# A three-part decoder block: layer norms of the chain on ScalarE, weighted values with the head innermost, k ahead of q in the first batch

## What was changed

The normalisations of the chain move from GpSimd to ScalarE. GpSimd computed (x - mean) * rstd; ScalarE computes rstd * x + shift, and VectorE computes shift = -mean * rstd in one more operation behind the Newton steps. `flat` holds its values with the head innermost instead of the dimension, so the ScalarE copy writes it with a stride, and the normalisation of the weighted values reads and writes it head by head. In the first batch k is projected ahead of q, and VectorE takes the low parts of k and q ahead of the Newton steps of the other three batches instead of behind them. The steps at which the chain's links and the other items are placed are redrawn. The number of steps, the order of the score groups and all matmuls stay.

```diff
@@ -82,39 +82,39 @@
 
 
 
-WEIGHTS_AT = (5, 13, 12, 16, 17, 21)
-
-TURN_AT = ((0, 0), (0, 0), (1, 1))
+WEIGHTS_AT = (4, 13, 12, 16, 16, 21)
+
+TURN_AT = ((0, 0), (1, 1), (1, 0))
 Q1_AT = (2, 9, 18)
 K1_AT = (5, 10, 17)
-V1_AT = (7, 14, 25)
-K2_AT = (19, 29, 34, 42)
-V2_AT = (23, 31, 37, 43)
+V1_AT = (7, 14, 23)
+K2_AT = (19, 29, 34, 40)
+V2_AT = (22, 31, 37, 43)
 PAD_AT = {
-    (0, 1): (3, 7),
-    (0, 2): (13, 15),
+    (0, 1): (4, 7),
+    (0, 2): (12, 13),
     (0, 3): (17, 18),
-    (1, 0): (24, 24),
+    (1, 0): (23, 26),
     (1, 1): (31, 31),
-    (1, 2): (38, 39),
+    (1, 2): (39, 39),
     (1, 3): (43, 43),
 }
 
 PASS2_AT = 3
 
-READY = (0, 5, 14, 15, 29, 38, 40, 39)
+READY = (0, 6, 12, 18, 26, 38, 35, 43)
 FLIP_AT = 2
 
 
 CHAIN = {
-    (0, 0): (19, 43, 45, 22, (23, 23), 23, 50, 53),
-    (0, 1): (24, 52, 55, 28, (29, 30), 30, 64, 67),
-    (0, 2): (31, 68, 71, 35, (35, 36), 36, 76, 77),
-    (0, 3): (38, 80, 81, 41, (41, 42), 42, 87, 87),
-    (1, 0): (42, 89, 91, 45, (46, 47), 47, 99, 100, 50, 53),
-    (1, 1): (49, 102, 103, 52, (54, 54), 54, 112, 112, 59, 60),
-    (1, 2): (51, 109, 111, 55, (55, 57), 55, 116, 119, 60, 62),
-    (1, 3): (59, 121, 122, 63, (65, 65), 66, 137, 139, 70, 71),
+    (0, 0): (19, 42, 43, 21, (22, 22), 23, 50, 53),
+    (0, 1): (24, 52, 55, 28, (29, 29), 30, 64, 66),
+    (0, 2): (32, 68, 71, 36, (36, 36), 37, 77, 79),
+    (0, 3): (39, 82, 83, 41, (42, 43), 43, 88, 89),
+    (1, 0): (43, 91, 91, 45, (46, 47), 48, 99, 100, 50, 53),
+    (1, 1): (49, 102, 103, 51, (53, 54), 54, 112, 112, 58, 60),
+    (1, 2): (51, 109, 111, 55, (55, 55), 56, 117, 119, 60, 63),
+    (1, 3): (59, 120, 124, 63, (65, 65), 66, 136, 139, 70, 71),
 }
 
 INIT_AT = (1, 0, 2)
@@ -253,6 +253,7 @@
         rstd = sb("rstd", [P, 4, 2])
         newton = sb("newton", [P, 4, 2])
         half_var = sb("half_var", [P, 4, 2])
+        shift = sb("shift", [P, 4, 2])
 
         w_small_s = sb("w_small_s", [P, KC, 3 * E + NX])
         wo_s = [w_small_s[:, :, 0:E], w_small_s[:, :, 2 * E:3 * E]]
@@ -395,7 +396,7 @@
             return link
 
 
-        first = [("turn", 0, 0), ("q1", 0), ("k1", 0), ("v1", 0)]
+        first = [("turn", 0, 0), ("k1", 0), ("q1", 0), ("v1", 0)]
         later = []
         for s in range(line.steps):
             later += line.items.get((s, 0), []) + line.items.get((s, 1), [])
@@ -452,7 +453,7 @@
         def flat_of(a, b):
 
             h, d = NH[a], DH[a] + 1
-            return flat[:, (B * a + b) % 2, :, 0:h * d].rearrange("p q (h d) -> p q h d", d=d)
+            return flat[:, (B * a + b) % 2, :, 0:h * d].rearrange("p q (d h) -> p q d h", d=d)
 
         def place_of(a, b):
             return (B * a + b) % NPLACE
@@ -532,7 +533,7 @@
                                  part[:, buf, :, :].rearrange("p c s -> p (c s)").bitcast(F32))\
                       .then_inc(s_kst[b], 16)
 
-            sp.wait_ge(s_high, 1)
+            sp.wait_ge(s_high, split_of["q1", 0] + 1)
             for half in range(2):
                 for i, part in enumerate((high, high, low)):
                     if i == 2 and half == 0:
@@ -657,17 +658,6 @@
                         pad(*arg)
                     if what == "init":
                         init(*arg)
-                    if what == "norm":
-
-                        a, b = arg
-                        k = norm_of[a, b]
-                        pool.wait_ge(s_rstd, k - B + 1)
-                        if k > B:
-                            pool.wait_ge(*in_psum("turn", *NORM_ORDER[k - 1]))
-                        for h in range(2):
-                            last = pool.tensor_scalar(xn[:, h, :], res[:, 2 * b + h, :], mean_var[:, k % 4, h, 0:1],
-                                                      rstd[:, k % 4, h:h + 1], ALU.subtract, ALU.mult)
-                        last.then_inc(s_xn, 1)
 
         @block.scalar
         def _(act):
@@ -731,7 +721,7 @@
 
                         act.wait_ge(s_norm, unit - 1)
                     heads = slice(2 * (g % RUN) + g // RUN, H1, G1) if a == 0 else slice(HG * g, HG * g + HG)
-                    last = copy(flat_of(a, b)[:, :, heads, :],
+                    last = copy(flat_of(a, b)[:, :, :, heads].rearrange("p q d j -> p q j d"),
                                 src.rearrange("p (q j r) -> p q j r", q=2, j=HG)[:, :, :, 0:d])
                 elif kind == "back":
                     last = copy(o_T[:, :, :], src.rearrange("p (c t) -> p c t", c=KC))
@@ -816,6 +806,17 @@
                             act.dma_start(down[:, DOWN_CUT:FC - 1, :], w_down[:, DOWN_CUT:FC - 1, :])\
                                .then_inc(s_moe, 16)
                             act.dma_start(down[0:FL, FC - 1, :], w_down_last).then_inc(s_moe, 16)
+                    if what == "norm":
+
+                        a, b = arg
+                        k = norm_of[a, b]
+                        act.wait_ge(s_rstd, k - B + 1)
+                        if k > B:
+                            act.wait_ge(*in_psum("turn", *NORM_ORDER[k - 1]))
+                        for h in range(2):
+                            last = act.activation(xn[:, h, :], res[:, 2 * b + h, :], ACT.Identity,
+                                                  bias=shift[:, k % 4, h:h + 1], scale=rstd[:, k % 4, h:h + 1])
+                        last.then_inc(s_xn, 1)
                 for what, *arg in line.afterwards.get(s, []):
                     if what == "gates_a":
                         act.wait_ge(s_ga, order["gates_a"][tuple(arg)] + 1)
@@ -931,9 +932,9 @@
                 dve.wait_ge(s_x[b], 16)
                 moments(b, b)
                 variance(b)
+            low_part(("k1", 0))
+            low_part(("q1", 0))
             rsqrt(1, B)
-            low_part(("q1", 0))
-            low_part(("k1", 0))
             for b in range(1, B):
                 normed(b, b, xn_first[:, b])
 
@@ -980,12 +981,12 @@
                         d, h, unit = DH[a], NH[a], B * a + b
                         view = flat_of(a, b)
                         dve.wait_ge(*copied("flip", last_group[a, b]))
-                        link(dve.reciprocal(o_rec[:, :, 0:h], view[:, :, :, d]))
+                        link(dve.reciprocal(o_rec[:, :, 0:h], view[:, :, d, :]))
                         if unit >= 1:
 
                             dve.wait_ge(*in_psum("back", (unit - 1) // B, (unit - 1) % B))
-                        dve.tensor_tensor(o_norm[:, :, :].rearrange("p q (d h) -> p q h d", h=h), view[:, :, :, 0:d],
-                                          o_rec[:, :, 0:h, None].to_broadcast([P, 2, h, d]), ALU.mult)\
+                        dve.tensor_tensor(o_norm[:, :, :].rearrange("p q (d h) -> p q d h", h=h), view[:, :, 0:d, :],
+                                          o_rec[:, :, None, 0:h].to_broadcast([P, 2, d, h]), ALU.mult)\
                            .then_inc(s_norm, 1)
                     if what == "low":
                         low_part(tuple(arg))
@@ -1005,7 +1006,9 @@
                             if i + j < 2:
                                 link(last)
                         if i == 1:
-                            last.then_inc(s_rstd, 1)
+                            link(last)
+                            dve.scalar_tensor_tensor(shift[:, k % 4, :], mean_var[:, k % 4, :, 0], -1.0, y,
+                                                     ALU.mult, ALU.mult).then_inc(s_rstd, 1)
                     if what == "gates_a":
                         b, = arg
                         dve.wait_ge(*copied("router", b))
@@ -1094,6 +1097,7 @@
                             last = mm(dst[:, S * n:S * n + S], w, xnT[:, c, b * S:b * S + S], c == 0, c == KC - 1)
                 elif kind == "k1":
                     b = it[1]
+                    pe.wait_ge(*copied("turn", 0, b))
                     for n in range(2):
                         for c in range(KC):
                             for i in range(SLOTS):
```

## What the kernel has to compute

```python
x = x + attn(layernorm(x), Wq, Wk, Wv, Wo)             # 32 heads of 8, 8 groups of keys, causal
x = x + xattn(layernorm(x), ctx, Wq, Wkv_expand, Wout) # 16 heads of 16, keys and values from ctx, causal
x = x + ffn(layernorm(x), gate_w, w_gate, w_up, w_down, sw_gate, sw_up, sw_down)

def layernorm(x, eps=1e-05):
    m = jnp.mean(x, axis=-1, keepdims=True)
    v = jnp.var(x, axis=-1, keepdims=True)
    return (x - m) / jnp.sqrt(v + eps)
# ffn: softmax router, the 2 best of 8 experts (256 -> 176 -> 256, silu), and a shared expert
# x: 4 batches x 256 positions x 256, all in float32
```

## Where the time went without the edit

| What | Value |
|---|---|
| time, median of 3 runs | 397.24 us (396.26 to 398.45) |
| profiled execution, its own time | 399.7 us |
| its span | 398.0 us |
| PE busy | 367.4 us (92%) |
| DVE busy | 237.8 us (60%) |
| ACT busy | 190.7 us (48%) |
| POOL busy | 181.3 us (46%) |
| chain that ended last, by engine | PE 61%, DVE 15%, issue 12%, POOL 7%, ACT 3% |

### Its profile

The page is one execution under the profiler, slowest core; times in us unless marked ns, Lnnn a source line. Parts: engine busy times, 40 slices in busy tenths (PEclk is TensorE's granted clock), DMA queues, the critical chain, the costliest instruction groups (busy, mean ns, idle before and its releaser), DMA issues.

```text
span 398.0 us, 7068 instructions
## 1 busy us (share of the span) xinstructions
PE 367.4 (92%) x2568; PEld 267.6 (67%) x2568; DVE 237.8 (60%) x523; ACT 190.7 (48%) x382; POOL 181.3 (46%) x253
## 2 busy tenths in 40 slices
PE   7789999999989999989779989779999998999995
PEld 7555655566556565567558777567878886888884
DVE  6867565556845794647446865676664574544442
ACT  1212556656635675645214668325455545454441
POOL 3481635564281384456252635613446334445431
PEclk9789999999969999999997999869999999999998
DMA  4517055277205327541540000000000000100001
GB/s 145 190 38 141 4 81 169 85 150 103 77 2 81 59 30 101 62 63 17 85 79 2 4 6 2 2 0 0 3 0 2 0 2 0 55 1 2 0 0 56
DMA packets 9331, 18.88 MB, mean 47 GB/s; under 512 B 1104, under 2 KB 3584, under 8 KB 9296
## 3 DMA queue, kind: packets, MB, share of 16 engines
q1 hardware_dynamic: 8144, 12.37, 18.2%
q10 hardware_dynamic: 1152, 6.05, 4.8%
HBM read 7.50 MB, written 1.05 MB: 21 GB/s over the span
## 4 chain that ended last, share of the span: by engine, by line
PE 61%; DVE 15%; issue 12%; POOL 7%; ACT 3%; DMA 1%; DVEq 0%; POOLq 0%; ACTq 0%
PE ps L1057 36%; PE ps L1063 16%; POOL xn L668 4%; PE ps L1078 3%; DVE neg_row L961 2%; PE ps L1131 2%; DVE neg_row L958 2%; POOL down_half L653 2%; PE ps L1086 2%; POOL up_half L647 1%; DVE newton L227 1%; DVE stats L831 1%; DVE newton L228 1%; DVE low L913 1%; PE ps L1137 1%
## 5 line engine op out<-in xcount | busy, mean ns | idle before, releaser
L637 POOL TENSOR_SCALAR_AFFINE_SELECT probs<-probs 128x512 f32<-128x512 f32 (+1 forms) x112 | 64.3, 587 | 93.8 <-ACT probs L764 75.8
L1063 PE MATMUL ps<-x_half,up_half 128*128 128x512 f32 (+1 forms) x312 | 76.8, 395 | 2.4 <-POOL up_half L647 2.4
L1057 PE MATMUL ps<-q_stack,k_heads 104*128 104x512 f32 (+2 forms) x224 | 69.2, 403 | 0.0
L647 POOL TENSOR_TENSOR up_half<-up_s,up_half 128x512 fp32r<-128x512 f32 (+1 forms) x26 | 32.7, 1257 | 75.1 <-ACT up_half L675 75.1
L1057 PE MATMUL ps<-k_heads,q_stack 96*128 96x512 f32 (+1 forms) x160 | 63.2, 460 | 3.9 <-DVE neg_row L950 1.9
L764 ACT ACTIVATE probs<-ps 128x1024 f32<-128x1024 f32 x48 | 49.1, 1024 | 35.4 <-PE ps L1057 34.9
L1063 PEld LDWEIGHTS ps<-x_half,up_half 128*128 128x128 f32 (+1 forms) x312 | 55.4, 183 | 15.5 <-issue 1.5
L958 DVE TENSOR_REDUCE neg_row<-ps 128x4 f32<-128x1024 f32 x32 | 39.2, 1224 | 30.0 <-PE ps L1057 30.0
L605 POOL TENSOR_SCALAR k_heads<-k_rep,head_mask 104x256 fp32r<-104x256 f32 (+1 forms) x48 | 35.1, 749 | 22.2 <-DVE k_rep L907 19.8
L1063 PE MATMUL ps<-down_half,hid_half 128*128 128x256 f32 (+1 forms) x312 | 44.9, 294 | 0.0
L1057 PE MATMUL ps<-probs,v 128*32 128x256 f32 (+1 forms) x768 | 42.2, 338 | 1.7 <-ACT flat L675 1.0
(11 more groups left out here) (116 smaller groups left out, 526.1 us busy)
## 6 DMA issues: line engine op xcount, KB each, us to landing
q_stack<-high SPq DMA_DIRECT2D x14, 256.0 KB, 5.6
up_s<-in_w_up ACTq DMA_DIRECT2D x4, 792.0 KB, 4.3
k_rep<-high SPq DMA_DIRECT2D x8, 256.0 KB, 5.6
q_stack<-low SPq DMA_DIRECT2D x7, 256.0 KB, 6.0
down<-in_w_down ACTq DMA_DIRECT2D x2, 768.0 KB, 4.8
res<-in_x SPq DMA_DIRECT2D x4, 256.0 KB, 4.2
k_rep<-low SPq DMA_DIRECT2D x4, 256.0 KB, 6.2
out<-res SPq DMA_DIRECT2D x4, 256.0 KB, 2.4
```

What stands on the lines that cost most here:

```text
L637: pool.affine_select(out=blk, in_=blk, compare_op=ALU.is_ge, fill=0.0, base=0, pattern=[[0, 512 // width], [1, P]], channel_multiplier=-1)\
L647: pool.tensor_tensor(lo, w, hi, ALU.subtract).then_inc(s_uplo, 1)
L1057: return pe.matmul(dst, lhsT, rhs, start=start, stop=stop)
L1063: last = pe.matmul(dst, a, b, start=start and k == 0, stop=stop and k == len(todo) - 1, **more)
```

## Forecast, written ahead of the run

The prediction took TensorE to bound the kernel nearly everywhere, with its matmuls unchanged. Its terms, 1.9 + 1.7 + 1.2 + 0.2 - 0.5 = 4.5 us saved, gave 392.8 us, range 388.5 to 397.6.

## Timing with the edit

The edit cost 1.0% of the run time.

The changed kernel takes 401.29 us (median of 4 executions, 400.32 to 402.37); the kernel before took 397.14 us beside it (396.26 to 398.45). The ratio is 1.010, 95% interval 1.0066 to 1.0135: slower by 1%. Where the two measures differ, a size is given as the range between them. The profiled execution of before took 399.7 us, more than its median, so the two spans, 398.0 and 398.6 us, stand closer together than the kernels.

What follows compares the result with a forecast made beforehand.

Steps and rivals of the forecast that it cites:

- a loss of 0.5 us: At the start: low part of k about 2.5 us earlier, q about 2 us later; net loss 0.5 us.
- the store of q: At the start: q comes about 2 us later, and its stores into the stack end the wait.
- the time outside the start: Gains after the start, counted as 1.9, 1.7, 1.2 and 0.2 us, 5.0 us in all.
- The wait for the normalised tile near 111 us: At 111 us TensorE waited 1.89 us for the second half; this should vanish, counted as 1.9 us.
- the slow clock behind it: TensorE's granted clock of 0.77 from 105 to 120 us: 3.4 us at most to regain, 1.7 counted.
- Between the last exponential and the experts: Near the attention stage's end, TensorE idles 3.3 us; the shorter chain should give about 1.2 us.
- The pair of normalisations: A unit's two normalisations, moved to ScalarE: estimated 0.8 us instead of 2.43 us on GpSimd.
- the 0.2 counted: Normalised output, 1117 ns before, may lose its stride; 0.2 us counted as gain.
- its strongest way to the other side: ScalarE works in order: normalisations awaiting Newton steps stall exponentials, plus a new slow stretch, giving 400 us; chance of slower 0.10.

## Looking back

### Why the prediction was wrong

**The main cause.** The change makes the kernel slower through the new order of the first batch. With q ahead of k and the Newton steps ahead of the low parts again, and all else changed, the kernel took 393.5 instead of 401.3 us and was faster than the kernel before, which took 396.9 us beside it (ratio 0.9857). That order alone, put into the kernel before, took it from 396.9 to 401.4 us (ratio 1.0185). In the traces the first exponential of 1024 columns started at 46.33 us in the changed kernel and at 38.60 us before.

**The step that failed: the start was counted as a loss of 0.5 us.** It cost 7.8 us in the changed kernel by the medians of all executions, and about 9.7 us by the ratios to before. The prediction saw that k would be ready earlier and q later, and took only the store of q into account. It missed VectorE's queue. The Newton steps of batches 1 to 3 now stand behind the low part of q, for whose high part VectorE sat idle 1.25 us, and then took 3.6 instead of 2.2 us beside GpSimd's masking. So the six normalisations behind them began at 18.76 instead of 15.57 us. There they ran beside GpSimd's memsets instead of its masking, and took 7.38 instead of 3.39 us; with the memsets moved to an earlier idle time of GpSimd they took 2.03 us. Two of the six show how:

```profile
19.39 1.29 POOL L622 MEMSET select<- 8x1408 bf16 x1
19.40 1.43 DVE L855 TENSOR_SCALAR probs<-res,mean_var,rstd 128x256 f32<-128x256 f32 x1
...
20.74 2.16 POOL L616 MEMSET v<- 128x2432 f32 x1
20.75 2.29 DVE L855 TENSOR_SCALAR probs<-res,mean_var,rstd 128x256 f32<-128x256 f32 x1
```

The second began 0.01 us after GpSimd's memset and took 2.29 us against the memset's 2.16, where six with nothing beside them take 2.03 us, 0.34 us each. Five of the six ended 0.14 to 0.15 us after a memset or select of GpSimd ended, whatever its length; the sixth took 0.40 us. By the Trainium skill, SBUF — State Buffer, section "Who interferes with whom", VectorE in its two-port modes, which `tensor_scalar` can enter, shares a port pair with GpSimd, and whichever is issued first holds it for its whole instruction while the other is blocked. The durations agree: 2.29 us against 0.34. The row maxima, read from PSUM, took 0.69 us beside the same memsets in the kernel before, as elsewhere.

TensorE transposes the normalised batch 1 ahead of its first scores and waited 4.53 us there; VectorE reached the first row maximum 5.0 us later than before. With GpSimd's memsets moved away, the kernel took 398.7 instead of 401.3 us. The store of q that the prediction did count was worth more than it said: with only the Newton steps put back, TensorE waited 3.46 us for the store of q's low part, and the first exponential came 3.0 us later than with q ahead.

**A second miss: the load of expert weights.** One step earlier, it was issued 0.54 us ahead of the store of the negative maxima, and TensorE waited 1.70 us for that store. With the load at its old step the wait was gone and the kernel took 397.8 us and stood at 1.0009 of before (0.9966 to 1.0052), not 1.010; in the trace it is worth 2.5 us. The wait is there with the old start too (1.69 us), so it comes on top of what the new order costs. The prediction passed over that number of the table.

**What came out near the count: the time outside the start.** The prediction counted 5.0 us there. With the start put back, the kernel was faster than before by 3.4 us by the medians and by 1.4%, 5.7 us, by the ratio. The wait for the normalised tile near 111 us went, as it said, and the slow clock behind it: from 105 to 120 us TensorE was busy 14.58 instead of 13.01 us, at a granted clock of 1.00 instead of 0.77, that is at its 2.4 GHz level all the time. It counted 1.9 + 1.7 = 3.6 us there, and the stretch from score group 14 to 19 is 3.9 us shorter. But another wait for such a tile came, 2.72 us at 204.70 us, so the sum of these waits did not fall: 4.1 us against 3.6. Another 3.9 us, between groups 31 and 36, the prediction had nowhere. Between the last exponential and the experts it counted 1.2 us; the two traces show 3.4 (18.9 to 15.5 us), but this stretch takes 17.0 to 18.9 us in two traces with the old operations and tables and 14.7 to 18.0 in five with the new ones, so its gain isn't settled. The pair of normalisations was estimated at 0.8 us and takes 1.09, against 2.43. `o_norm` fell by 0.24 us, near the 0.2 counted, while the copies ahead of it, which now write with a stride, rose from 239 to 323 ns each.

**Right in sum by luck, wrong in cause.** The prediction gave these gains to the shorter operations and nothing to the redrawn steps. With the operations alone, in the old steps but for one moved link, the kernel took 401.0 us against 396.5 for the kernel before, 1.0122 of it (1.004 to 1.0205). So the operations bring no gain in the old steps, and the difference of the two, from 1.0122 to 0.9857, belongs to the redrawn steps, the moved link among them. Whether the redrawn steps would bring it without the new operations was not tried. What the traces show of the reason is what the prediction gave as its strongest way to the other side: ScalarE waits in order. In the old steps it sat idle 9.4 us before the norms, once 2.25 us with an exponential behind it, against 3.9 us in the redrawn ones, and TensorE waited 6.8 us for ScalarE's copies into `flat`, against 1.7. The Trainium skill, PSUM — Partial Sum Buffer, section "Engine vs sequencer instructions", says that ScalarE's queue is strictly first in, first out; the trace agrees, the exponential started only behind the norm, 3.25 us after ScalarE's work before the wait had ended (103.94 + 0.37 to 107.56 us).

**What stays open.** The new start costs more in the changed kernel than in the kernel before: 7.8 against 4.5 us by the medians, about 9.7 against 7.3 by the ratios, 7.9 against 4.6 at the first exponential in the traces. Of that difference of 3.4 us in the traces, 2.4 are there at the first row maximum: with q ahead the redrawn steps bring it to 19.19 us, the old ones to 21.04, while with k ahead it comes at 26.06 and 25.54 us, behind the slowed normalisations in both. Where the rest comes from was not tried, and neither was which part of the new order, the place of the Newton steps or k ahead of q, costs more, nor which of the redrawn steps bring the gain.

### What to carry to other kernels

When an operation moves forward in an engine's queue, price what it pushes back, its waits included, and look at what the other engines run beside the pushed work at its new time: here two low parts of 0.7 us each, with waits of 0.5 and 1.3 us for their inputs, moved ahead of the Newton steps, and the six normalisations behind these began 3.2 us later, met memsets and took twice as long. An operation moved to an engine that works in order needs its step drawn anew, after its input is surely ready; here the new operations were 1.2% slower than before in the old steps, and 0.9% to 1.4% faster with the redrawn ones. Check what is issued just ahead of a small store on the critical path: here a large load 0.54 us ahead of it cost TensorE a wait of 1.7 us.

### What the runs showed of the hardware

Beside a GpSimd memset, a VectorE `tensor_scalar` from SBUF to SBUF over 128x256 float32 took up to 2.29 us instead of 0.34, and ended 0.14 us after the memset. Six of them took 3.39 us beside GpSimd's masking, 7.38 us beside its memsets and selects, and 2.03 us with nothing beside them. A small VectorE `tensor_scalar` of the Newton steps, 128x6, took 1.13 us beside the masking instead of 0.17. The 32 KB store of the negative maxima was used 3.4 us after its issue without a wait when no load was ahead of it, and only after 5.5 us when an expert weight load had been issued 0.54 us before. A ScalarE copy with the innermost write strided took 323 ns instead of 239. VectorE's product over the same values took 1117 ns and, with only the start changed, 1219 ns in the old layout; with the head innermost it took 881 ns and, in the old steps, 722 ns. A ScalarE activation with scale and bias over 128x256 float32 in SBUF took 598 ns, where its copy of as many elements from PSUM took 368 and GpSimd's normalisation 1217 ns.
